# The end of a graph network's last layer: K, Q, V products in four PSUM banks, residuals two chunks ahead, x turned in one pair of banks

**Profiler page.** The page is one execution under the profiler, slowest core; times in us unless marked ns, Lnnn a source line. Parts: engine busy times, 40 slices in busy tenths (PEclk is TensorE's granted clock), DMA queues, the critical chain, the costliest instruction groups (busy, mean ns, idle before and its releaser), DMA issues. The chain is left out here.

```text
span 2433.9 us, 49929 instructions
## 1 busy us (share of the span) xinstructions
PE 1989.0 (82%) x14794; PEld 1725.3 (71%) x14795; DVE 1383.3 (57%) x3295; ACT 999.7 (41%) x2671; POOL 949.2 (39%) x942
## 2 busy tenths in 40 slices
PE   7888888884999999999897487777777777777775
PEld 3666666663799999998675276767676767676765
DVE  5999999995431111343223355565656565656564
ACT  4788888884210000111212243434343434343432
POOL 3123222320000000000000377777777777777775
PEclk9999999997999999999997555555555555555555
DMA  1577777888688787775652385555555555555552
GB/s 54 80 120 119 120 119 112 127 119 165 203 305 291 289 291 288 283 281 211 202 202 87 96 211 157 162 158 163 157 163 155 165 154 166 154 166 156 164 157 62
DMA packets 226472, 415.72 MB, mean 171 GB/s; under 512 B 132014, under 2 KB 151492, under 8 KB 216644
## 3 DMA queue, kind: packets, MB, share of 16 engines
q1 hardware_dynamic: 187585, 334.92, 50.9%
q0 software_dynamic: 38784, 79.48, 12.2%
HBM read 347.87 MB, written 66.43 MB: 170 GB/s over the span
## 5 line engine op out<-in xcount | busy, mean ns | idle before, releaser
L2321 POOL DMA_INDIRECT attention_windowed_vkv<-kv_dram,ttention_windowed_vsrc x808 | 779.0, 964 | 247.0 <-issue 228.9
L2412 PE MATMUL attention_windowed_vps_e<-attention_windowed_vwe,attention_windowed_vattr 97*128 97x96 f32 x1616 | 404.9, 432 | 100.2 <-DVE ttention_windowed_vscore L2487 72.4
L2426 PE MATMUL attention_windowed_vps_s<-attention_windowed_hot,attention_windowed_vmsg 128*104 128x32 f32 x1616 | 320.4, 362 | 180.6 <-DVE attention_windowed_vmsg L2491 156.7
L2426 PEld LDWEIGHTS attention_windowed_vps_s<-attention_windowed_hot,attention_windowed_vmsg 128*104 128x104 f32 x1616 | 296.4, 288 | 216.8 <-DVE attention_windowed_vmsg L2491 177.7
L2412 PEld LDWEIGHTS attention_windowed_vps_e<-attention_windowed_vwe,attention_windowed_vattr 97*128 97x128 f32 x1616 | 365.5, 331 | 110.2 <-issue 61.3
L1228 PE MATMUL graph_layers_acc<-graph_layers_w_tab,graph_layers_g 125*96 125x125 f32 x3750 | 417.7, 269 | 0.0
L668 ACT ACTIVATE add_edges_hot_lo<-add_edges_hot_lo,parts 128x128 bf16<-128x128 bf16 x1212 | 371.5, 387 | 88.5 <-DVE add_edges_hot_lo L750 88.5
L1228 PEld LDWEIGHTS graph_layers_acc<-graph_layers_w_tab,graph_layers_g 125*96 125x96 f32 x3750 | 406.6, 163 | 0.0
L718 PE MATMUL add_edges_ps_four<-add_edges_hot,add_edges_hot_lo 128*128 128x200 bf16 x2424 | 330.4, 257 | 0.0
L1061 POOL CAST graph_layers_g<-graph_layers_w_tab 125x480 bf16<-125x480 f32 x5 | 3.4, 672 | 807.6 <-ACT graph_layers_w_tab L1110 794.5
L2354 ACT ACTIVATE attention_windowed_vmsg<-ttention_windowed_vscore 128x32 f32<-128x32 f32 x202 | 46.3, 229 | 570.9 <-DVE ttention_windowed_vscore L2487 570.3
(11 more groups left out here) (233 smaller groups left out, 2353.8 us busy)
## 6 DMA issues: line engine op xcount, KB each, us to landing
graph_layers_w_tab<-w_blocks SPq DMA_DIRECT2D x75, 1562.5 KB
graph_layers_c_tab<-c_blocks SPq DMA_DIRECT2D x75, 800.0 KB
w_blocks<-strip SPq DMA_DIRECT2D x25, 1562.5 KB, 14.8
attention_windowed_vattr<-in_attr_T SPq DMA_DIRECT2D x202, 192.0 KB
attention_windowed_vdrow<-dstf_dram SPq DMA_DIRECT2D x202, 192.0 KB
c_blocks<-add_edges_counts SPq DMA_DIRECT2D x25, 800.0 KB, 5.7
attention_windowed_vkv<-kv_dram,ttention_windowed_vsrc POOLq DMA_INDIRECT x808
ttention_windowed_q_rows<-q_dram SPq DMA_DIRECT2D x202, 18.0 KB
```

Of the source, the lines that this page charges most:

```text
L2321: nc.gpsimd.indirect_dma_start(out=kv[s][:, k, :], out_offset=None, in_=kv_dram, in_offset=bass.IndirectOffsetOnAxis(ap=src4[s][:, k:k + 1 ...
L2412: nc.tensor.matmul(ps_e[s % BANKS][:, k, :], attr[:, s, k * P:(k + 1) * P], wes[:], start=True, stop=True)
L2426: last = nc.tensor.matmul(ps_s[s % 2], msg[s][:, k, :], hot[s][:, k, :], start=k == 0, stop=k == Q4 - 1)
```

**Timings so far.**

| | us |
|---|---|
| median of 3 runs | 2436.9 (2435.78 to 2440.53) |
| the profiled execution | 2435.84, span 2433.9 |
| last relu pass of `graph_layers` begins | 1314.06 |
| attention stage begins | 1388.12 |
| VectorE / ScalarE / GpSimd / TensorE busy, share of the span | 57% / 41% / 39% / 82% |
| granted TensorE clock, 1318 to 1358 | 0.50 |

**Task.**

```python
def _L2_gnn_ref(x, edge_index, ...):
    identity = x
    h = _graph_norm(_gcn_conv(x, edge_index, W1, b1), gn1_w, gn1_b, gn1_a)
    h = relu(h) + identity
    identity = h
    h2 = _graph_norm(_gcn_conv(h, edge_index, W2, b2), gn2_w, gn2_b, gn2_a)
    return relu(h2) + identity
...
def _L3_gnn_ref(x, edge_index, edge_attr, ...):
    Q_h, K_h, V_h = x @ Wq + bq, x @ Wk + bk, x @ Wv + bv      # 8 heads of 12
    E = edge_attr @ We + be
    score = K_h[src] * Q_h[dst] / sqrt(12) * E
    score = exp(clip(score.sum(-1), -5, 5))
    return segment_sum(V_h[src] * score, dst) / (segment_sum(score, dst) + 1e-6)
...
x = _layernorm(x + _L2_gnn_ref(x, ...))
x = _layernorm(x + _L3_gnn_ref(x, ...))
```

**Modification.** The products go to four banks (`deg[0]`, `deg[1]`, `acc[1]`, `prod[1]`), and x is turned into the one pair `acc[0]`, `prod[0]`. Both copies of the turned x are now ScalarE's. Relu and residual run two chunks ahead instead of one, in both of the last two passes. TensorE's order within a chunk becomes: turn x, turn the chunk after next node-major, product of this chunk; before, the product was that of the chunk before. The memset of the row of ones in `xT` moves into the aggregation loop. The split of Q's last chunk moves from GpSimd to VectorE.

```diff
@@ -918,6 +918,7 @@
         turn = [mem.ps(f"turn{s}", [P, BANK]) for s in range(2)]
         prod = [mem.ps(f"prod{s}", [P, BANK]) for s in range(2)]
         deg = [mem.ps(f"deg{s}", [P, BANK]) for s in range(2)]
+        ps_out = [deg[0], deg[1], acc[1], prod[1]]
 
         loaded = mem.sem("loaded")
         crow_loaded = mem.sem("crow_loaded")
@@ -962,8 +963,7 @@
         shift5_ready = mem.sem("shift5_ready")
         out_ready = mem.sem("out_ready")
         out_turned = mem.sem("out_turned")
-        xT_act = mem.sem("xT_act")
-        xT_dve = mem.sem("xT_dve")
+        xT_ready = mem.sem("xT_ready")
         ones_ready = mem.sem("ones_ready")
         kvq_ps = mem.sem("kvq_ps")
         kvq_read = [mem.sem("kvq_read_act"), mem.sem("kvq_read_dve")]
@@ -972,6 +972,7 @@
         q_rest = mem.sem("q_rest")
         q_middle = mem.sem("q_middle")
         q3_ready = mem.sem("q3_ready")
+        last_q3_ready = mem.sem("last_q3_ready")
         tables_stored = mem.sem("tables_stored")
         mem.sems.append(last_stored)
         block = ctx.enter_context(nc.Block())
@@ -1044,14 +1045,17 @@
                 sp.wait_ge(kvq_read[1], hi // 2)
                 area = slice(PB * L * c, PB * L * (c + 1))
                 sp.dma_start(kv_dram[area, :].rearrange("(t p) c -> p t c", p=L), kvq(c)[:, :, 0:2 * D]).then_inc(tables_stored, 16)
-                sp.wait_ge(q3_ready, c + 1)
+                if c < CHUNKS - 1:
+                    sp.wait_ge(q3_ready, c + 1)
+                else:
+                    sp.wait_ge(last_q3_ready, 1)
                 sp.dma_start(q3_dram[area, :].rearrange("(t p) c -> p t c", p=L), g3[0:L, chunk(c), :]).then_inc(tables_stored, 16)
             sp.wait_ge(tables_stored, 16 * (2 + 2 * CHUNKS))
 
         @block.gpsimd
         def _(pool):
 
-            for c in range(CHUNKS):
+            for c in range(CHUNKS - 1):
                 hi = PB * (c + 1)
                 pool.wait_ge(kvq_read[0], (hi + 1) // 2)
                 pool.wait_ge(kvq_read[1], hi // 2)
@@ -1107,12 +1111,13 @@
                 for t in range(PB * c, PB * (c + 1)):
                     if t % 2 == 0:
                         act.wait_ge(kvq_ps, t + 1)
-                        nc.scalar.copy(kvq(c)[:, t - PB * c, :], deg[t % 2][0:L, 0:D3]).then_inc(kvq_read[0], 1)
+                        nc.scalar.copy(kvq(c)[:, t - PB * c, :], ps_out[t % len(ps_out)][0:L, 0:D3]).then_inc(kvq_read[0], 1)
 
             def xT_copy(c):
                 act.wait_ge(out_turned, c + 1)
                 at = PB * c * L
-                nc.scalar.copy(xT[0:D, at:at + 4 * L], acc[c % 2][0:D, 0:4 * L]).then_inc(xT_act, 1)
+                nc.scalar.copy(xT[0:D, at:at + 4 * L], acc[0][0:D, 0:4 * L])
+                nc.scalar.copy(xT[0:D, at + 4 * L:at + PB * L], prod[0][0:D, 0:L]).then_inc(xT_ready, 1)
 
             for k in range(PASSES):
                 for b in range(NT):
@@ -1157,16 +1162,15 @@
                                              scale=gs[:, 3:4]).then_inc(relu_ready, 1)
 
                     relu(0)
+                    relu(1)
                     for c in range(CHUNKS):
-                        if c + 1 < CHUNKS:
-                            relu(c + 1)
+                        if c + 2 < CHUNKS:
+                            relu(c + 2)
                         if k == 4:
                             act.wait_ge(hT_turned, c + 1)
                             split(CHUNKS + c, turn[c % 2][0:L, 0:PB * D].rearrange("p (j d) -> p j d", d=D))
                             split_on(CHUNKS + c)
                         else:
-                            if c > 0:
-                                xT_copy(c - 1)
                             act.wait_ge(var5_ready, c + 1)
                             nc.scalar.activation(sd5[:], var5[:], ACT.Sqrt, bias=eps[:, 0:1]).then_inc(sd5_ready, 1)
                             act.wait_ge(shift5_ready, c + 1)
@@ -1176,7 +1180,7 @@
                             done.then_inc(out_ready, 1)
                             if c > 0:
                                 out_copies(c - 1)
-            xT_copy(CHUNKS - 1)
+                            xT_copy(c)
             out_copies(CHUNKS - 1)
 
         @block.tensor
@@ -1287,35 +1291,32 @@
                     def out_turn(c):
 
                         pe.wait_ge(out_ready, c + 1)
-                        if c >= 2:
-                            pe.wait_ge(xT_act, c - 1)
-                            pe.wait_ge(xT_dve, c - 1)
+                        if c >= 1:
+                            pe.wait_ge(xT_ready, c)
                         for u in range(PB):
-                            into = acc[c % 2][0:D, u * L:(u + 1) * L] if u < 4 else prod[c % 2][0:D, 0:L]
+                            into = acc[0][0:D, u * L:(u + 1) * L] if u < 4 else prod[0][0:D, 0:L]
                             last = nc.tensor.transpose(into, x[0:L, PB * c + u, :], ident[0:L, 0:L])
                         last.then_inc(out_turned, 1)
 
                     def out_product(c):
 
-                        pe.wait_ge(xT_act, c + 1)
-                        pe.wait_ge(xT_dve, c + 1)
+                        pe.wait_ge(xT_ready, c + 1)
                         if c == 0:
                             pe.wait_ge(ones_ready, 1)
                         for t in range(PB * c, PB * (c + 1)):
-                            if t >= 2:
-                                pe.wait_ge(kvq_read[t % 2], t // 2)
-                            nc.tensor.matmul(deg[t % 2][0:L, 0:D3], xT[0:D + 1, t * L:(t + 1) * L], wkvq[:], start=True, stop=True).then_inc(kvq_ps, 1)
+                            if t >= len(ps_out):
+                                pe.wait_ge(kvq_read[t % 2], t // 2 - 1)
+                            nc.tensor.matmul(ps_out[t % len(ps_out)][0:L, 0:D3], xT[0:D + 1, t * L:(t + 1) * L], wkvq[:], start=True, stop=True).then_inc(kvq_ps, 1)
 
                     half(0)
+                    half(1)
                     for c in range(CHUNKS):
-                        if c + 1 < CHUNKS:
-                            half(c + 1)
                         if k == 5:
-                            if c > 0:
-                                out_product(c - 1)
                             out_turn(c)
-                    if k == 5:
-                        out_product(CHUNKS - 1)
+                        if c + 2 < CHUNKS:
+                            half(c + 2)
+                        if k == 5:
+                            out_product(c)
 
         @block.vector
         def _(dve):
@@ -1506,6 +1505,8 @@
                 nc.vector.tensor_scalar(var5[0:L], var5[0:L], 1.0 / D, None, ALU.mult)
                 dve.drain()
                 nc.vector.scalar_tensor_tensor(var5[0:L], dif5[0:L], 0.25, var5[0:L], ALU.mult, ALU.add).then_inc(var5_ready, 1)
+                if c + 2 < CHUNKS:
+                    residual(1, c + 2)
                 dve.wait_ge(sd5_ready, c + 1)
                 nc.vector.reciprocal(sd5[0:L], sd5[0:L])
                 dve.drain()
@@ -1513,17 +1514,12 @@
                 if c > 0:
                     out_copies(c - 1)
 
-            def xT_copy(c):
-                dve.wait_ge(out_turned, c + 1)
-                at = (PB * c + 4) * L
-                nc.vector.tensor_copy(xT[0:D, at:at + L], prod[c % 2][0:D, 0:L]).then_inc(xT_dve, 1)
-
             def out_copies(c):
 
                 for t in range(PB * c, PB * (c + 1)):
                     if t % 2 == 1:
                         dve.wait_ge(kvq_ps, t + 1)
-                        nc.vector.tensor_copy(kvq(c)[:, t - PB * c, :], deg[t % 2][0:L, 0:D3]).then_inc(kvq_read[1], 1)
+                        nc.vector.tensor_copy(kvq(c)[:, t - PB * c, :], ps_out[t % len(ps_out)][0:L, 0:D3]).then_inc(kvq_read[1], 1)
 
             nc.vector.memset(mv[:], 1.0)
             nc.vector.memset(var5[:], 1.0)
@@ -1546,15 +1542,16 @@
                 for j in range(first + 1, first + NT):
                     sums(j)
                     stats(j - 1)
+                    if i == 1 and j == first + 3:
+                        nc.vector.memset(xT[D:D + 1, :], 1.0).then_inc(ones_ready, 1)
                 stats(first + NT - 1)
                 scales(i)
-                if i == 1:
-                    nc.vector.memset(xT[D:D + 1, :], 1.0).then_inc(ones_ready, 1)
                 residual(i, 0)
+                residual(i, 1)
                 for c in range(CHUNKS):
-                    if c + 1 < CHUNKS:
-                        residual(i, c + 1)
                     if i == 0:
+                        if c + 2 < CHUNKS:
+                            residual(i, c + 2)
                         dve.wait_ge(hT_turned, c + 1)
                         split(CHUNKS + c, rows_of(c))
                         if c > 0:
@@ -1563,8 +1560,18 @@
                         layer_out(c)
                 if i == 0:
                     split_on(2 * CHUNKS - 1)
-            xT_copy(CHUNKS - 1)
             out_copies(CHUNKS - 1)
+            c = CHUNKS - 1
```

(10 more changed lines are left out.)

**After the run.** Change in run time: -0.49%.

The change takes the kernel from 2436.9 to 2425.8 us (medians of six runs each), a ratio of 0.9951 with a 95% interval of 0.9938 to 0.9964: 11.0 us faster, between 8.8 and 15.1 by the interval.

What follows compares the result with a forecast made beforehand. After the last aggregation the engines' own work was to bind, not GpSimd gathers, unless stores hold the end. Memset -2.4, chunks -8.8 and last split -1 us made together -12 us: 2425 us, between 2419 and 2431.

Steps and rivals of the forecast that it cites:

- The earlier order at the end of the fifth aggregation: End of the aggregation before the last: a small gain from the earlier order, given no size, within the range.
- The memset: Before the first residual after the last aggregation: moving the memset of ones off VectorE's path into the loop gives about -2.4 us.
- The chunks: Last stretch: four banks and residuals two chunks ahead cut the step from 10.4 to 8.2 us, -8.8 us over four steps.
- TensorE as the new limit: Chunk steps of the last stretch: TensorE becomes the limit at 5.16 + 2 x 1.36 + about 0.3, some 8.2 us a chunk.
- a product burst of 5.16 us that was to shrink hardly: Each chunk of the last stretch: five products cost TensorE 5.16 us, and the burst itself hardly shrinks.
- The last split: End of the last stretch: moving the last split of Q to VectorE gives an estimated -1 us.
- The tail: Last stores before the attention: closer chunks make stores queue more, so the 9.4 us may grow by 1 to 3 us.
- The strongest way to the other side: Turning x in one bank pair: ScalarE's copies stretch chunks from 10.4 to 12 us, ending about 2440 us; slower 0.02.

**Why the prediction was right in its number, and which of its steps missed.**

The forecast was 2425 us, 12 us less than before; 2425.8 was measured. That the number came out so near was luck in part: several terms of the sum were wrong, and their errors had opposite signs.

**The main cause.** In the last stretch, from the relu of the sixth aggregation to the attention stage, the compute ended 17.6 us earlier (the last split of Q ends 47.1 us after the relu instead of 64.7), and the stores gave 6.1 us of that back: from the last split to the attention 15.5 us pass instead of 9.4. That leaves 11.45 us. The earlier order at the end of the fifth aggregation gave 3.0 us more, which the forecast had only as a small gain without a size, and the memset in the loop took 0.6 back. In the traces these are 13.9 us; in the measured medians it is 11.0 us in all (8.8 to 15.1).

**The memset was sized nearly rightly.** The forecast took 2.4 us for moving the memset of the row of ones off VectorE's path. The first residual now starts 0.94 us after the relu, before 3.36, and x of the first chunk comes 2.2 us earlier; the 0.6 us in the loop were not in the sum. With the memset's move and the new order in the fifth aggregation's end alone, the kernel took 2432.3 us instead of about 2437, by 0.9979 (0.9962 to 0.9996).

**The chunks: right in direction, wrong in the limit and the size.** Five chunks of five tiles go through this stretch, and x is the layer's output of a chunk. The forecast took four steps from x to x of 10.4 us, which were to fall to 8.2 us, with TensorE as the new limit and a product burst of 5.16 us that was to shrink hardly. Before, the steps were 7.1, 12.0, 10.3 and 10.4 us; with the change they are 6.0, 8.2, 7.3 and 6.1 us, 12.2 us less over four chunks and not 8.8. The step that failed is that TensorE is the limit in every chunk. It was in the second step: from 1326.0 to 1338.7 TensorE was busy for all of 12.70 us at a granted clock of 0.50, and this step has the 8.2 us forecast. The first step waits for no product, as x of chunk 1 is written from 1329.36 on and the products of chunk 0 end at 1332.9. In the last step TensorE stood for 3.71 us, waiting for a copy of ScalarE that came behind x of the chunk before.

Nor did the products cost 5.16 us in every chunk. After the stretch without a pause the clock stood at 0.99 for most products of chunk 2. It was back at 0.50 after the pause of 3.7 us, for those of chunk 3, and it stood at 0.98 for those of chunk 4, which took 2.69 us. These are the two levels of 1.2 and 2.4 GHz that the Trainium skill's page TensorE: Matmul & The Clock Gate names in its part on the HAM clock gate; this trace agrees, with 5.16 us for the burst at the one and 2.69 at the other. The fast last burst brought a gain that the sum did not have: from x of the last chunk to the last product copy 9.5 us pass instead of 11.8. It is not in every execution. In the kernel with the stores cut in two the last burst ran at 0.50, and this piece took 12.0 us. How much of the shorter steps comes from the upper clock in chunk 2, no run shows.

**It takes both the banks and the distance.** The forecast named both and did not ask what each gives alone. With the products back in two banks the stretch was 68.4 us instead of 62.6, since VectorE waited 20.9 us for products in its copies (10.1 with four banks). With four banks but relu and residual one chunk ahead it was 70.4 us, since VectorE waited 15.5 us for relus that stood behind ScalarE's copies (3.3 with two chunks ahead). The time from x of chunk 0 to x of chunk 4, in us:

| | one chunk ahead | two chunks ahead |
|---|---|---|
| two banks | 39.8 | 36.7 |
| four banks | 39.6 | 27.6 |

Four banks give 0.2 us alone, the distance 3.1, both together 12.2. Each field is one trace. The upper left kernel also has the old order of TensorE and ScalarE and alternating banks for x, so the table separates those from the two parts only roughly. The end of the compute (62.3 and 58.0 us after the relu with two banks, 56.0 and 47.1 with four) tells the two apart less well: the last product burst took 5.16 and 4.51 us in the first two kernels and 2.69 in the other two, by the clock that it happened to meet, and the upper left one still has its last split on GpSimd.

**The last split gave nothing.** The forecast counted 1 us for moving it to VectorE. The split itself became 0.9 us shorter. With it on GpSimd again the attention began 62.1 us after the relu, with it on VectorE 62.6: its store waited in either case for the issue of the store ahead.

**The tail was mis-sized, and with it the limit.** The forecast let it grow by 1 to 3 us in its range and by nothing in its sum; it grew by 6.1. That the stores hold it was shown twice. With the Q pieces' stores taken out of the stretch, the compute ended at 46.0 us, as it did with them within 1.1, and the attention began at 51.1 instead of 62.6. With each store cut into 112 and 13 partitions it began at 53.8, and the whole kernel took 2412.8 us. In the changed kernel the DMA share stood at 0.33 to 0.35 from 1340.4 to 1374.0 without a pause. The stores of the five chunks are 4.2 MB, by estimate 8.2 us a chunk at 103 GB/s. So the 8.2 us a chunk that were forecast for TensorE were about the pace of the stores, by luck. What the compute gained beyond that pace was given back in the tail. The traces had shown the rate before the change already: while a store ran, the 16 DMA engines were busy by 0.33 in the mean at 99 GB/s, no more. The Trainium skill's page DMA: Bandwidth & Descriptors, in the section on why a DMA increments its semaphore by 16, states that a DMA goes to the largest number of engines, at most 16, that divides the slowest dimension of both its sides; for 125 partitions that is 5, or 0.31 of 16. The plateau of 0.33 to 0.35 lies close to it. By the same rule 112 partitions go to 16 engines. With the stores cut the share was 0.95 to 0.97 while one ran, which agrees.

**The strongest way to the other side did not come.** It was that turning x in one pair of banks would stretch a chunk to 12 us, by ScalarE's copies between turn and product. TensorE did wait for these copies, by 0.82 us ahead of the last chunk's first product, but no chunk took more than 8.2 us.

**What to carry to other kernels.**

In a ring of engines that hand chunks to each other, a second wait can stand right behind the first: over the chunks, more banks and a longer distance gave 0.2 and 3.1 us alone and 12.2 together, so undo them one at a time before you credit either. When the compute of a stage is made shorter, read what ends the stage from the other side too: the DMA share while stores wait, and how long an issue takes. Here the share stayed at a third of the 16 engines with work queued, and the stores did lie on about a third of them; cutting 125 partitions into 112 and 13 took another 8.8 us out of a stretch from which the whole change had taken 11.45. What the cut gives without the change was not run.

**What the hardware showed that was not expected.**

- A store of 125 partitions kept the mean DMA share at 0.33 to 0.35 and about 92 to 108 GB/s also with more stores waiting; cut into 112 and 13 partitions, the same bytes went at a share of 0.95 to 0.97 and about 250 GB/s while a store ran.
- With stores queued, the issue of the next took the sync engine up to 3.7 us instead of 0.25 us.
- TensorE's granted clock rose to 0.99 inside this stage after 12.7 us without a pause, and the same ten matmuls took 2.69 us instead of 5.16. Before the change the last burst ran at 0.50, though a stretch of 1.5 us in the chunk ahead of it stood at 1.00.
